# P*V for two key tiles at once on even tiles, projection pieces and slots on odd ones, in a fused attention and mixture-of-experts kernel

## The chip, the cores and the metric

The kernel runs on the eight cores of one Trainium2 chip. The time is in device microseconds (us) of the slowest core, from one launch that does all the work. Each core works by itself: it has half of one sequence's queries (2048 tokens) and all 4096 tokens of that sequence as keys.

## The reference

One layer on x of shape 4 x 4096 x 1024. Attention: 16 heads of 64 columns, queries and keys normalised by their root mean square, scores divided by 8, softmax over 4096 keys, the output of each head times a sigmoid gate, then an output projection. Cut down:

```python
qg = x @ Wq + bq                      # Q (1024 columns) and gate (16)
K = x @ Wk + bk;  V = x @ Wv + bv
Q = _rmsnorm(Q, qn_w);  K = _rmsnorm(K, kn_w)
attn = softmax(einsum('bhqd,bhkd->bhqk', Q, K) / sqrt(64))
out = einsum('bhqk,bhkd->bhqd', attn, V) * sigmoid(gate)[..., None]
x = _layernorm(x + out.reshape(B, N, D) @ Wo + bo)
# then: x = _layernorm(x + shared expert + 2 of 16 routed experts)
```

## The kernel before

The heads go in eight pairs, c = 0 to 7. In a pair there are four blocks of 512 queries with 32 tiles of 128 keys each, so 128 steps, and n counts 1024 steps over all pairs (NIT). A step n consists of:

- **scores** ("s", L450 and L453): two products of K (64 rows each, one head in the upper half of TensorE's rows, one in the lower) with 512 queries, into one of two buffers of psS (n % 2). They wait until the exponential of n - 2 has read that buffer.
- **the exponential** (L584, ScalarE): 128 x 1024 from psS to slot n % 8 of Pring. It waits until P*V and the sum have read that slot.
- **P*V** ("pv", L465 and L467): two products with 64 columns of V each, one head in the left half of TensorE's columns and one in the right, adding up in psO over the 32 key tiles. The first of a block of queries waits for VectorE's copy of psO to Osb (L686).
- **sums for the denominator** ("psum", L699, L709, L714, L719, VectorE): for each four steps a chain of two to four additions over Pring and Psum. After 16 steps the sum goes through a product with ones into psD ("den", L476 and L478). After 32 steps ScalarE takes Ln and Exp of it ("epi1", L592 and L596), and a product spreads the gate ("epi2", L489), which VectorE multiplies in (L729, L732).

The projections of pair c + 1 run inside pair c as pieces: for each of 12 blocks of 512 K or Q columns four pieces of four products ("kq", L505), VectorE's evacuation and square ("kqe", L647 and L652), a product that sums the squares ("ss", L520; VectorE adds it to stats, L661 and L665); for each of eight blocks of V eight pieces of eight products of 128 columns ("vp", L549; evacuation "vpe", L678); and 12 products that spread the norms ("bc", L530 and L532), which VectorE multiplies in (L672). All of them write the two banks of psP, and which bank each takes follows from the order of the steps (`psp_uses`); a step waits until the bank's previous user has been read by VectorE.

In the last pair there is nothing left to project. From step 938 on (42 of the pair) slots of the output projection and the first layer norm run instead: 8 slots for each of 16 tiles of 128 tokens. Each slot has a part of the output product ("wo", two products on the whole array, L841), and beside it, by slot, VectorE's addition and statistics ("p1", "st": L880, L884 to L889), ScalarE's reciprocal root ("sa", L868 and L870), the normalised tile ("xb", L892), its transpose on TensorE ("xt", L851) and copy to x2T ("xe", L897), and the product for the router ("sc", L859; copy L903).

One list, ATT, written by `attention_steps`, sets the order on every engine: each engine walks the list and does its own part of each step, in order, with semaphores between engines. When pieces come is decided by a credit: each step adds PROJ_US / 122 = 0.419 and each piece takes its cost (0.53 a kq, 0.27 an ss or bc, 0.3 a vp), and pieces are issued while the credit is above 0. The evacuation behind a piece costs 0 and is listed when the next piece is due.

GpSimd loads weights by DMA on steps "wload" and "late", and in the last pair adds the output bias to the residual tiles (L786). The expert stages come after ATT.

Of the kernel before, what the change touches and what calls it, by code (L numbers as in the profile page):

```python
# [23 lines left out]
NIT = NP * NQC * KT  # L24
# [11 lines left out]
PROJ_US = 12 * 4 * 0.53 + 24 * 0.27 + 8 * 8 * 0.3  # L36
# [39 lines left out]
def pair_pieces(c):  # L76

    for j in range(12):
        for h in range(4):
            yield 0.53, ("kq", c, j, h)  # L80
            if j >= 1 and h == 1:
                yield 0.27, ("ss", c, j - 1)
        yield 0.0, ("kqe", c, j)
    for h in range(8):
        yield 0.3, ("vp", c, 0, h)
        if h == 3:
            yield 0.27, ("ss", c, 11)
    yield 0.0, ("vpe", c, 0)
    yield 0.0, ("rstd", c)
    for h in range(8):  # L90
        yield 0.3, ("vp", c, 1, h)
    yield 0.0, ("vpe", c, 1)
    for i in range(6):
        for h in range(8):
            yield 0.3, ("vp", c, 2 + i, h)
            if h in (1, 4):
                yield 0.27, ("bc", c, BC_ORDER[2 * i + (h == 4)])
        yield 0.0, ("vpe", c, 2 + i)
    if c + 2 < NP:
        yield 0.0, ("wload", c + 2)  # L100


def ln1_slots():


    for i in range(NT + 2):
        for m in range(8):
            slot = []
            if i < NT:
                slot.append(("wo", i, m // 4, m % 4))  # L110
            if m == 0 and 1 <= i <= NT:
                slot += [("p1", i - 1, 1), ("st", i - 1)]
            if m == 1 and 2 <= i:
                slot.append(("sc", i - 2))
            if m == 2 and 2 <= i:
                slot.append(("se", i - 2))
            if m == 3 and 1 <= i <= NT:
                slot.append(("sa", i - 1))
            if m == 4 and i < NT:
                slot.append(("p1", i, 0))  # L120
            if m == 5 and 1 <= i <= NT:
                slot.append(("xb", i - 1))
            if m == 6 and 1 <= i <= NT:
                slot.append(("xt", i - 1))
            if m == 7 and 1 <= i <= NT:
                slot.append(("xe", i - 1))
            yield slot


def attention_steps():  # L130

    yield ("s", 0)
    pieces, credit = iter(()), 0.0
    slots, given, ready = ln1_slots(), 0, 0
    for n in range(NIT + 10):
        if n + 1 < NIT:
            yield ("s", n + 1)
        if 1 <= n <= NIT:
            yield ("pv", n - 1)
        if n >= 20 and (n - 5) % 16 == 15 and n - 5 < NIT:  # L140
            yield ("den", (n - 5) // 16)
            if (n - 5) % 32 == 31:
                yield ("epi1", (n - 5) // 32)
        if n >= 40 and (n - 9) % 32 == 31 and n - 9 < NIT:
            yield ("epi2", (n - 9) // 32)
        if n % 128 == 0 and n // 128 + 1 < NP:
            pieces, credit = pair_pieces(n // 128 + 1), 0.0
        credit += PROJ_US / 122
        while credit > 0:
            cost, step = next(pieces, (credit, None))  # L150
            credit -= cost
            if step:
                yield step
        if n > 128 * (NP - 1) + 40 and (n - 11) % 32 == 31:
            ready = 32 * ((n - 11) // 32 - NQC * (NP - 1) + 1)
        for _ in range(1 if n < NIT else 2):
            if given < ready:
                given += 1
                yield from next(slots)
        if 1 <= n <= NIT and (n - 1) % 4 == 3:  # L160
            yield ("psum", (n - 1) // 4)
        if n % 128 == 126:
            for _, step in pieces:
                yield step
        if n == 128 * (NP - 1):
            yield ("late",)
    for slot in slots:
        yield from slot
# [14 lines left out]


ATT = list(prolog_steps()) + list(attention_steps())
FFN = list(ffn_steps())

# [1294 lines left out]
```

## Time and profile before

| | |
|---|---|
| median of 3 runs | 1944.51 us (1939.43, 1944.51, 1977.46) |
| profiled execution | 1937.4 us, its span on the slowest core 1935.9 us |
| spans of the eight cores | 1921.5 to 1935.9 us |
| granted TensorE clock, mean of a core | 0.954 to 0.961 |
| busy in the span | TensorE 1634.1 us (84%), ScalarE 1287.0 (66%), VectorE 1215.1 (63%), GpSimd 356.7 (18%) |
| exponentials (L584) | 1024, 1068.4 us busy, 120.3 us of ScalarE idle ahead of them |

The shares are averages over stages with different limits. The attention loop lies between 97 and 1324 us of the span; before it are the projections of the first pair, after it the rest of the first layer norm, the experts and the second layer norm. Times in rows are microseconds from the span's start on the slowest core. A row of the order of instructions gives start, duration, engine, line, operation, tiles and count; what stands in brackets is idle time ahead of it and what ended it. Matmul ends are modelled, so starts are the better measure.

### The profile page before, as it was taken

How to read it: one execution, taken by the hardware profiler on the slowest of the kernel's cores; microseconds unless marked ns; L12 is line 12 of the kernel's file. 1: busy time of each engine (PE TensorE's matmuls, PEld its weight loads, DVE VectorE, ACT ScalarE, POOL GpSimd, SP SyncE). 2: the span in 40 equal slices, each digit the busy share in tenths (PEclk: the TensorE clock that was granted, in tenths of full speed). 3: DMA queues.
4: the chain of work that ended last, by engine and by line, in shares of the span. 5: the costliest groups of instructions: out<-in, count | busy, mean ns of one | idle time of the engine just before them, and what ended most of it. 6: DMA issues, size and time to landing. Idle time of an engine off the chain costs nothing.

```text
span 1935.9 us, 42775 instructions; the slowest of 8 cores (1921.5 to 1935.9 us)
## 1 busy us (share of the span) xinstructions
PE 1634.1 (84%) x14372; PEld 811.0 (42%) x14372; DVE 1215.1 (63%) x1698; ACT 1287.0 (66%) x1405; POOL 356.7 (18%) x298
## 2 busy tenths in 40 slices
PE   4799899889988989899989877886789999999940
PEld 2433423423423433433433421222567667766630
DVE  2477778777778778778778778877663211122237
ACT  0099999999999999999999987773101222222237
POOL 2010000010010010010000043334303344443335
PEclk9899999999999999999999987997899999999975
DMA  9597097097097098088000073003006999992137
GB/s 158 82 106 87 11 110 74 3 111 80 2 107 86 2 100 92 2 94 99 2 2 1 2 161 69 23 23 88 23 13 213 326 327 324 330 309 95 42 112 272
DMA packets 87330, 201.47 MB, mean 104 GB/s; under 512 B 12736, under 2 KB 47936, under 8 KB 77268
## 3 DMA queue, kind: packets, MB, share of 16 engines
q0 software_dynamic: 70384, 160.18, 46.5%
q1 hardware_dynamic: 16740, 38.56, 5.4%
q8 instruction: 128, 2.10, 0.4%
q14 instruction: 78, 0.64, 0.1%
HBM read 273.89 MB, written 79.17 MB: 182 GB/s over the span
## 4 chain that ended last, share of the span: by engine, by line
PE 67%; DVE 13%; issue 10%; ACT 8%; DMA 1%; POOL 1%; DVEq 0%; ACTq 0%; SPq 0%; POOLq 0%
PE psS L1150 14%; PE psO L465 13%; PE psS L450 12%; PE psP L505 7%; ACT Pring L584 5%; PE psP L549 5%; PE psO L1174 4%; DVE Psum L699 3%; PE psD L1174 3%; PE psP L841 2%; DVE Psum L709 2%; PE psP L1162 2%; PE psP L530 1%; DVE Psum L714 1%; DMA bvb<-bv_bc 1%
## 5 line engine op out<-in xcount | busy, mean ns | idle before, releaser
L584 ACT ACTIVATE Pring<-psS,ecol 128x1024 bf16<-128x1024 f32 x1024 | 1068.4, 1115 | 120.3 <-PE psS L453 102.0
L450 PE MATMUL psS<-Q_sb,K_sb 64*128 64x512 bf16 x1024 | 397.9, 389 | 56.7 <-ACT Pring L584 48.9
L465 PE MATMUL psO<-Pring,Vp 128*64 128x512 bf16 x1024 | 417.9, 408 | 8.0 <-DVE Osb L686 7.9
L467 PE MATMUL psO<-Pring,Vp 128*64 128x512 bf16 x1024 | 418.8, 409 | 0.0
L453 PE MATMUL psS<-Q_sb,K_sb 64*128 64x512 bf16 x1024 | 401.9, 393 | 0.0
L699 DVE TENSOR_TENSOR Psum<-Pring 128x2048 bf16<-128x2048 bf16 x256 | 322.5, 1260 | 8.5 <-ACT Pring L584 7.5
L1212 DVE TENSOR_TENSOR hbuf<-psS,sil 128x1024 bf16<-128x1024 f32 x39 | 47.7, 1224 | 333.8 <-PE psS L1150 212.4
L505 PE MATMUL psP<-xT,W_p 128*64 128x512 bf16 x1536 | 232.6, 386 | 7.3 <-DVE stats L665 4.2
L450 PEld LDWEIGHTS psS<-Q_sb,K_sb 64*128 64x128 bf16 x1024 | 94.7, 93 | 341.4 <-issue 312.4
L465 PEld LDWEIGHTS psO<-Pring,Vp 128*64 128x64 bf16 x1024 | 109.1, 107 | 247.1 <-issue 247.1
L709 DVE TENSOR_TENSOR Psum<-Psum 128x1024 bf16<-128x1024 bf16 x256 | 186.9, 730 | 39.5 <-DVE Psum L699 26.0
L549 PE MATMUL psP<-W_p,xT 128*64 128x128 bf16 x4096 | 178.3, 219 | 13.8 <-DVE K_sb L672 10.2
L549 PEld LDWEIGHTS psP<-W_p,xT 128*64 128x64 bf16 x4096 | 156.4, 110 | 56.9 <-issue 21.9
L1192 ACT ACTIVATE sil<-psS 128x1024 bf16<-128x1024 f32 x39 | 39.9, 1024 | 195.8 <-PE psS L1150 157.5
L767 POOL DMA_DIRECT2D W_p<-wqkv x6 | 3.3, 553 | 782.2 <-PE psP L549 696.3
L1200 ACT ACTIVATE eo<-psO 128x512 bf16<-128x512 f32 x62 | 37.0, 597 | 155.9 <-PE psO L1174 155.9
L1150 PE MATMUL psS<-xgT,wB 128*128 128x256 bf16 x992 | 113.5, 273 | 0.1
L1150 PE MATMUL psS<-xgT,wA 128*128 128x256 bf16 x992 | 113.4, 273 | 0.0
L505 PEld LDWEIGHTS psP<-xT,W_p 128*64 128x64 bf16 x1536 | 89.3, 110 | 52.5 <-issue 17.2
L467 PEld LDWEIGHTS psO<-Pring,Vp 128*64 128x64 bf16 x1024 | 109.2, 107 | 0.0
L1150 PEld LDWEIGHTS psS<-xgT,wA 128*128 128x128 bf16 x992 | 97.0, 98 | 17.9 <-issue 0.3
L1150 PEld LDWEIGHTS psS<-xgT,wB 128*128 128x128 bf16 x992 | 97.0, 98 | 11.6 <-issue 0.4
(184 smaller groups left out, 2101.1 us busy)
## 6 DMA issues: line engine op xcount, KB each, us to landing
wg<-w_gate POOLq DMA_DIRECT2D x16, 1024.0 KB, 51.3
wu<-w_up POOLq DMA_DIRECT2D x16, 1024.0 KB, 51.2
wd<-w_down POOLq DMA_DIRECT2D x16, 1024.0 KB, 50.4
eoslot<-eo SPq DMA_DIRECT2D x62, 256.0 KB
xT<-xTc POOLq DMA_DIRECT2D x8, 1024.0 KB, 38.9
xacc<-xkv SPq DMA_DIRECT2D x16, 512.0 KB, 18.9
y<-xacc SPq DMA_DIRECT2D x16, 512.0 KB
W_p<-wqkv POOLq DMA_DIRECT2D x8, 768.0 KB, 8.5
```

The lines of the kernel that those rows point to most:

```text
L450: t.matmul(psS[:, buf * 1024:buf * 1024 + 512], K_sb[wb][0:64, kof:kof + 128], Q_sb[wb][0:64, qof:qof + 512], start=True, stop=True, tile_ ...
L453: t.matmul(psS[:, buf * 1024 + 512:buf * 1024 + 1024], K_sb[wb][64:128, kof:kof + 128], Q_sb[wb][64:128, qof:qof + 512], start=True, stop= ...
L465: t.matmul(psO[0:64, :], Vp[wb][:, vof:vof + 64], Pring[:, pof:pof + 512], start=(kt == 0), stop=(kt == KT - 1), tile_position=(0, 0))
L467: t.matmul(psO[64:128, :], Vp[wb][:, vof + 64:vof + 128], Pring[:, pof + 512:pof + 1024], start=(kt == 0), stop=(kt == KT - 1), tile_posit ...
L505: mm = t.matmul(X[hh:hh + 64, :], W_p[:, woff + d * 128 + hh:woff + d * 128 + hh + 64], xT[:, tcx * 4096 + d * 512:tcx * 4096 + (d + 1) * ...
L549: mm = t.matmul(X[hh:hh + 64, q * 128:(q + 1) * 128], xT[:, tb * 4096 + d * 512 + q * 128 + hh: tb * 4096 + d * 512 + q * 128 + hh + 64], ...
L584: s.activation(Pring[:, slot * 1024:(slot + 1) * 1024], psS[:, buf * 1024:(buf + 1) * 1024], AF.Exp, bias=ecol[:], scale=0.125).then_inc(e ...
L699: v.tensor_tensor(Psum[:, 0:2048], Pring[:, po:po + 2048], Pring[:, po + 2048:po + 4096], ALU.add).then_inc(psum1_done, 1)
L709: v.tensor_tensor(Psum[:, to * 1024:(to + 1) * 1024], Psum[:, 0:1024], Psum[:, 1024:2048], ALU.add).then_inc(psum2_done, 1)
L1150: mm = t.matmul(psS[:, part * 1024 + mc * BLK:part * 1024 + (mc + 1) * BLK], w[:, d * M + mc * 128:d * M + (mc + 1) * 128], rows, start=(d ...
L1174: mm = t.matmul(psE[hh][:], hbuf[k % 2][:, mc * BLK + tl * 128:mc * BLK + (tl + 1) * 128], wD[r][:, mc * D + hh * 512:mc * D + (hh + 1) * ...
L1212: v.tensor_tensor(hbuf[k % 2][:], psS[:, 1024:2048], sil[k % 2][:], ALU.mult).then_inc(h_done, 1)
```

## The change

Only `attention_steps` changes. P*V of the steps n - 2 and n - 1 is listed together behind the scores of each even n, and none behind those of an odd n. The credit grows by twice as much on odd n (0.838) and by nothing on even n. In the last pair two slots are given on odd n and none on even n; past the last step two on each as before. The sums, the denominator and gate products keep their places in the list, which are all on even n (psum on n divisible by 4, den on n % 16 = 4, epi2 on n % 32 = 8). Banks of psP follow the new order by themselves.

```diff
     for n in range(NIT + 10):
         if n + 1 < NIT:
             yield ("s", n + 1)
-        if 1 <= n <= NIT:
+        if n > 0:
+            if n % 2 == 0 and n <= NIT:
+                yield ("pv", n - 2)
+                yield ("pv", n - 1)
+        elif n >= 1:
             yield ("pv", n - 1)
...
         if n % 128 == 0 and n // 128 + 1 < NP:
             pieces, credit = pair_pieces(n // 128 + 1), 0.0
-        credit += PROJ_US / 122
+        credit += n % 2 * PROJ_US / 61
         while credit > 0:
...
-        for _ in range(1 if n < NIT else 2):
+        for _ in range(n % 2 * 2 if n < NIT else 2):
             if given < ready:
```

## Rows read from the trace of the kernel before

**Rows 1.** Busy time by stretch: stretch, length, then busy us by engine, clock, DMA.

```profile
538.10:686.40 148.30, 133.53 (x1274) 54.53 (x1272) 115.66 (x156) 138.18 (x139) 7.22 (x11) 1.00 0.57 64
...
1131.50:1323.20 191.70, 154.37 (x844) 46.52 (x844) 152.91 (x188) 144.33 (x155) 66.51 (x22) 0.88 0.28 65
...
1131.50:1197.50 66.00, 43.49 (x190) 11.20 (x190) 52.70 (x37) 48.94 (x49) 36.26 (x14) 0.72 0.71 155
1197.50:1318.50 121.00, 106.18 (x625) 33.75 (x626) 96.11 (x144) 91.12 (x102) 30.25 (x8) 0.97 0.05 18
```

**Rows 2.** TensorE in order of time, end of an inner pair, no pieces.

```profile
682.09 0.37 PE L450 MATMUL psS<-Q_sb,K_sb 64*128 64x512 bf16 x1 [0.28 <-ACT Pring L584]
...
683.10 0.37 PE L450 MATMUL psS<-Q_sb,K_sb 64*128 64x512 bf16 x1 [0.28 <-ACT Pring L584]
```

**Rows 3.** TensorE in order of time, a block with one K piece.

```profile
550.83 0.39 PE L450 MATMUL psS<-Q_sb,K_sb 64*128 64x512 bf16 x1
...
551.14 0.40 PE L465 MATMUL psO<-Pring,Vp 128*64 128x512 bf16 x1
...
551.38 0.60 PE L505 MATMUL psP<-xT,W_p 128*64 128x512 bf16 x4
551.91 0.39 PE L450 MATMUL psS<-Q_sb,K_sb 64*128 64x512 bf16 x1
```

**Rows 4.** ScalarE in order of time, the exponentials of the same block.

```profile
551.43 2.20 ACT L584 ACTIVATE Pring<-psS,ecol 128x1024 bf16<-128x1024 f32 x2 [0.90 <-PE psS L453]
```

**Rows 5.** ScalarE in order of time, the exponential ahead of 683.10.

```profile
681.82 2.14 ACT L584 ACTIVATE Pring<-psS,ecol 128x1024 bf16<-128x1024 f32 x2
```

**Rows 6.** ScalarE in order of time, Ln and the next exponential.

```profile
1188.52 0.59 ACT L592 ACTIVATE lnD<-psD 128x512 f32<-128x512 f32 x1
...
1189.79 1.10 ACT L584 ACTIVATE Pring<-psS,ecol 128x1024 bf16<-128x1024 f32 x1
```

**Rows 7.** Waits of TensorE, 538.1 to 686.4: total us, times, longest.

```profile
PE psD L476 <- DVE Psum L719: 1.9, 4, 0.8
PE psP L549 <- DVE K_sb L672: 1.4, 1, 1.4
PE psP L520 <- DVE ksq L652: 1.4, 2, 1.0
PE psO L465 <- DVE Osb L686: 1.1, 4, 0.4
PE psP L505 <- DVE stats L665: 0.6, 1, 0.6
...
PE psP L489 <- DVE stats L661: 0.6, 1, 0.6
```

**Rows 8.** TensorE in order of time, a block with one slot.

```profile
1201.23 0.40 PE L465 MATMUL psO<-Pring,Vp 128*64 128x512 bf16 x1
...
1201.57 0.61 PE L841 MATMUL psP<-Wo_s,OgT 128*128 128x512 bf16 x2
1202.11 0.39 PE L450 MATMUL psS<-Q_sb,K_sb 64*128 64x512 bf16 x1
```

**Rows 9.** VectorE in order of time, tile 112 of the pair.

```profile
670.60 0.69 DVE L672 TENSOR_TENSOR Q_sb<-Q_sb,psP 128x512 bf16<-128x512 bf16 x1 [2.30 <-PE psP L532]
```

**Rows 10.** TensorE in order of time, tile 36 of the pair.

```profile
582.72 0.38 PE L520 MATMUL psP<-ksq,sel_s 128*64 128x512 bf16 x1 [0.96 <-DVE ksq L652]
```

**Rows 11.** VectorE in order of time, a chain of four and the evacuation behind.

```profile
577.61 1.22 DVE L699 TENSOR_TENSOR Psum<-Pring 128x2048 bf16<-128x2048 bf16 x1
...
581.13 0.75 DVE L647 TENSOR_SCALAR K_sb<-psP,bk_cs 128x512 bf16<-128x512 f32 x1
```

**Rows 12.** TensorE in order of time, last pair, lower clock.

```profile
1168.63 0.60 PE L450 MATMUL psS<-Q_sb,K_sb 64*128 64x512 bf16 x1
...
1169.74 0.60 PE L450 MATMUL psS<-Q_sb,K_sb 64*128 64x512 bf16 x1
```

**Rows 13.** Waits of TensorE, 1197.5 to 1318.5.

```profile
PE psP L841 <- DVE x2T L897: 12.7, 8, 2.7
```

## The prediction

> **What bounds the kernel now.** I read the time of the cores, then each engine's busy time by stretch, then the order of single instructions in a few stretches, then the waits. The attention loop is eight pairs of heads with 128 key tiles each. Of an inner pair's 148.3 us ScalarE is busy 138, TensorE 134 and VectorE 116 [rows 1]: no engine is far ahead of the others.
>
> Where ScalarE sets the pace, score products and so exponentials follow each other at 1.01 us [rows 2]. The scores have two buffers: scores start, 0.60 us later the exponential starts [rows 3, 4], and 1.28 us after that start the scores two tiles on may start [rows 2, 5]. The round is 1.88 us in the 2.01 of two tiles, so scores may be 0.13 us late and no more. From one score product to the next TensorE may therefore take 1.01 + 0.13 = 1.14 us; what is over that is lost on ScalarE.
>
> ScalarE's own need in a pair is 128 x 1.01 = 129, and four times Ln and Exp for the denominators (1.27 us from the start of Ln to that of the next exponential [rows 6]) = 5: 134 us. So 14 of the 148 us are lost. The waits of TensorE for VectorE in this pair are 1.9, 1.4, 1.4, 1.1, 0.6 and 0.6 us, 7.0 together [rows 7]; much of the rest is TensorE's own work, with a block of 1.09 us wherever a piece of projection stands in it [rows 3].
>
> The last pair takes 191.7 us, in two parts [rows 1]: 66 us with no pieces, TensorE's granted clock 0.72 on average and VectorE slow beside GpSimd's additions; then 121 us with the slots, where VectorE is busy 96, TensorE 106 and ScalarE 91.
>
> **The change, part by part.**
>
> *Seams.* Scores to P*V takes 0.31 us, P*V to a K or Q piece 0.24, the piece and back to scores 0.53 [rows 3]. A seam is a change of how the array is tiled: P*V to the output product, which has one, takes 0.34 [rows 8], so a seam is 0.10. That leaves 0.43 for the piece's two passes, 0.215 each; scores to P*V has a seam too, P*V to a piece none. A block today is 0.31 + 0.24 + 0.53 = 1.08. Afterwards an even block is scores and two P*V: 0.31 + 0.24 + 0.34 = 0.89 (the last with a seam). An odd block with two pieces is 0.31 + 0.43 + 0.53 = 1.27. The two come to 2.16, as today: each block still has one seam in and one out. Nothing is removed in pairs 0 to 6 except in the last two or three odd blocks of a pair, which hold no piece, and there ScalarE sets the pace anyway: 0.
>
> On P*V behind P*V the row and a rule differ. Four products of a piece with four weight loads start behind P*V in 0.24 us, with all 128 rows in use on both sides [rows 3]: their weights came in behind running products. The Trainium skill ("TensorE: Matmul & The Clock Gate", section "Part 3: Packing small matmuls") says that a weight load overlaps running products only where the row group differs, which by that rule would cost each second P*V its load of about 0.1 us. The sum goes by the row; the other case is rival C.
>
> *Blocks over 1.14 us.* By the credits (0.838 every second tile against 0.419 every tile) some 20 odd blocks of a pair hold two K or Q pieces. Each is 1.27 - 1.14 = 0.13 late: 2.6 us. Today runs of 1.08 lose some 0.8. Added: 1.8 us. A V piece streams half the columns of a K or Q piece, 0.22 us; three in one block are 0.31 + 3 x 0.22 + 0.10 = 1.07, which fits. The denominator product (8 in a pair) and the gate product (4) stand on tiles divisible by four and now have no piece beside them: 0.89 + 0.22 = 1.11 instead of 1.30, and 1.3 instead of about 1.5. Removed: 8 x 0.16 + 4 x 0.17, 2.0 us.
>
> *Waits relieved.* P*V of a new block of queries waits for the copy of psO, 1.1 us in four waits [rows 7]; it now comes one tile later: all gone. The denominator product waits 1.9 us; it now stands 0.24 later, and pieces that stood in VectorE's queue ahead of the sum (a broadcast product on tile 112 kept VectorE idle for 2.30 us [rows 9], a square sum on tile 64) go behind it: 1.5 gone. The square sum on tile 36 waited 0.96 us [rows 10] and moves to 37: 1.2 of 1.4 gone, with that of tile 13. The K/Q piece that waits 0.6 moves from tile 44 to 45: gone. Of the gate product's 0.6 some 0.2, and of the broadcast products' waits, too small for the rows shown, 0.5. The one wait of 1.4 for a V piece (tile 107) stays where it is. Together 5.1 us.
>
> *Waits added.* VectorE takes its queue in order. The sums over exponentials start on tiles divisible by four and last 3.52 us as a chain of four, and some 0.8 less for each operation fewer [rows 11]. Pieces on the tile behind now always stand behind it. The evacuation of K piece 2 moves from tile 16, ahead of a chain of four, to 17, behind it: 0.3 + 3.52 + 1.59 (evacuation to square sum [rows 10, 11]) = 5.4 us after block 16 begins, and TensorE is there at 3.4: 2.0 us late. K piece 9, the same behind a chain of three: 1.2. V piece 0 on tile 67 needs the bank of a square sum that is now behind a chain of four and the copy of psO: 1.2. V piece 7 on 115 behind a broadcast on 113: 0.9. Two smaller ones: 0.6. Together 5.9; bounds 0 (each a delay that another already made) and 7.
>
> Sum for a pair: 1.8 - 2.0 - 5.1 + 5.9 = +0.6, within what I can't resolve of 0. I take 0 for seven pairs, with ends of -5.3 (none of the added waits binds) and +4.5 a pair (the added ones bind, and of the relief only the psO copy and the blocks of the denominator and gate come).
>
> *Last pair, no pieces.* At the lower clock (1.2 GHz) a block of scores and one P*V takes 1.11 [rows 12]; a second P*V streams for twice 0.215, so an even block is 1.54. With a long even block the way round is scores, 0.8 to the exponential, 1.0 to the next, 1.28, and the block of 1.54: 4.6 for four tiles against 4.4 today. Some 8 groups of four: +1 us (0 to +4).
>
> *Last pair, slots.* A block today is 0.31 + 0.34 + 0.54 = 1.19 us [rows 3, 8], with a third seam between P*V and the output product. Two become 0.89 + 1.30 = 2.19 instead of 2.38: 43 odd tiles have slots, 43 x 0.19 = 8 us less. The output product waits 12.7 us in this stretch for VectorE's copy of x2T [rows 13]. Its reader moves from the second tile behind the chain of sums to the third: 5 of it go. VectorE is the floor: per eight tiles it needs some 10.9 us with the gaps between dependent operations, and has 121 / 79 x 8 = 12.2 today (121 us for 79 tiles). So -13 us, with ends of 0 (VectorE's order holds it) and -20.
>
> What hides the lateness of P*V by one tile: the exponentials have eight slots, and their release is late by one of eight. If that cover were gone, each exponential would wait up to 1 us. Loads on GpSimd's and the sync queue hang on pieces that come within a tile of where they did: 0. The stages behind attention keep their order: 0.
>
> Sum: 0 + 1 - 13 = -12 on the 1937.4 us of the profiled execution: 1925. The median shown, 1944.51, stands 7 above it, through one of three runs at 1977; the other two are 2 and 7 above. I forecast 1927.
>
> **Rivals.** *A, slower: VectorE's order.* Place: the odd tiles right behind the sums. Price as above, +4.5 a pair, x 7 = +31, with -12 for the last pair: 1957; if the slots gain nothing too, 1969. It decides from +1.7 a pair on (12 / 7). For it: VectorE has chains of 3.52 us and TensorE 1.14 us of room; two pieces in one block meet a full bank together. Against it: the 7.0 us of such waits today are there with the pieces spread evenly. *B, the coupling loosens:* relief comes and the added waits overlap with it: -5.3 x 7 - 12 = -49, 1888. For it: TensorE has an even block with 0.25 us to spare before each odd one; against it: lost time on ScalarE is not caught up. *C, a seam between two P*V:* a seam's 0.10 in each even block. At 0.99 it fits in 1.14, but with 1.27 it makes 2.26 for two tiles: some 33 x 0.10 = 3.3 a pair in the K and Q part, +23, with the slots' gain down by 4: 1937 + 23 - 8 = 1952. Against it: [rows 3]. This is what the rule of the Trainium skill named above would give. That the change does nothing in pairs 0 to 6 and little in the last is inside my forecast's own range.
>
> **Numbers.** Forecast 1927 (own range 1912 to 1942): 0.50. A: 0.25. B: 0.15. C: 0.10. The range 1890 to 1962 leaves out half of B and some 0.1 of A. A measurement of this kernel tells about 2% (39 us) from no change: under 1906 lies B, 0.15, with 0.01 of the forecast; over 1983 the far end of A, 0.05.
>
> **What would show it.** Even blocks of 0.89 and odd ones of 1.27 in the K/Q part (C: 0.99). No wait of P*V for the psO copy. The square sum of K piece 2 (tile 19) about 2 us late on the squares. Pairs at 147 to 150 us; 152 or more is A, under 144 B. The slots' stretch at 2.2 us for two tiles and some 108 instead of 121. Wrong is the forecast if the pairs move by over 3 us either way, or if the granted clock of the last pair changes.

## The result and the profile after

The changed kernel is slower: a ratio of 1.0127 to the kernel before, 95% interval 1.0089 to 1.0166. Its profiled execution took 1964.0 us where that of before took 1937.4; the span is 1962.5 instead of 1935.9. The forecast of 1927 was wrong, in its sign too. (On this chip many executions fall into a state with a lower clock on one die; the ratio leaves them out, which is why it and not the median is used.)

Busy time by stretch, pair 3 (the fourth, the same as in rows 1) and the slots of the last pair, changed kernel, the columns as in rows 1 (stretch, length, then TensorE, its weight loads, VectorE, ScalarE, GpSimd, clock, DMA):

```profile
555.40:708.30 152.90, 133.88 (x1272) 50.62 (x1272) 116.14 (x156) 138.63 (x140) 7.35 (x12) 0.99 0.54 62
1228.90:1349.10 120.20, 108.17 (x666) 36.24 (x664) 100.48 (x155) 95.42 (x110) 34.06 (x8) 0.93 0.05 19
```

The pair takes 152.9 us where it took 148.3 [rows 1], with the same work on every engine: 133.9 and 133.5 us on TensorE, 116.1 and 115.7 on VectorE. From the starts of the exponentials, pair 0 is 7.5 us longer (152.8 for 145.3) and the six inner ones 2.4 to 5.0, in all 33.0. In the last pair the tiles without slots take 63.7 us instead of 62.5 and those with slots 120.2 instead of 129.2. What follows attention takes 613.4 instead of 612.2. The sum, 33.0 + 1.2 - 9.0 + 1.2 = 26.4, is the difference of the spans (26.6) to within 0.2.

Waits of TensorE in pair 3, changed kernel (total us, times, longest):

```profile
PE psS L454 <- ACT Pring L588: 5.1, 7, 1.2
PE psP L524 <- DVE ksq L656: 4.6, 5, 1.6
PE psP L553 <- DVE stats L669: 2.3, 1, 2.3
PE psP L553 <- DVE K_sb L676: 1.4, 1, 1.4
PE psD L480 <- DVE Psum L723: 0.9, 2, 0.5
PE psP L553 <- DVE Q_sb L676: 0.7, 1, 0.7
```

Against rows 7: no wait for the psO copy any more, 0.9 us instead of 1.9 at the denominator product, but 4.6 instead of 1.4 at the product that sums squares and a new wait of 2.3 us at a V piece. With the smaller ones (0.6, 0.5, 0.4, 0.3) it is 11.7 us behind VectorE, where rows 7 with 0.3 more had 7.3. The difference of 4.4 is near the 4.6 that the pair is longer by. Not all of that need be the waits themselves: the granted clock falls more often in the changed kernel, which is taken up at the end.

Here is how such a wait arises. First TensorE, then VectorE, changed kernel, tiles 16 to 19 of pair 3:

```profile
576.53 0.37 PE L454 MATMUL psS<-Q_sb,K_sb 64*128 64x512 bf16 x1
...
576.85 1.05 PE L509 MATMUL psP<-xT,W_p 128*64 128x512 bf16 x8
577.84 0.39 PE L454 MATMUL psS<-Q_sb,K_sb 64*128 64x512 bf16 x1
...
578.16 0.40 PE L469 MATMUL psO<-Pring,Vp 128*64 128x512 bf16 x1
...
578.40 0.38 PE L469 MATMUL psO<-Pring,Vp 128*64 128x512 bf16 x1
...
578.72 0.39 PE L454 MATMUL psS<-Q_sb,K_sb 64*128 64x512 bf16 x1
...
580.68 0.38 PE L524 MATMUL psP<-ksq,sel_s 128*64 128x512 bf16 x1 [1.57 <-DVE ksq L656]
```

```profile
575.55 1.22 DVE L703 TENSOR_TENSOR Psum<-Pring 128x2048 bf16<-128x2048 bf16 x1 [0.29 <-ACT Pring L588]
576.88 0.69 DVE L713 TENSOR_TENSOR Psum<-Psum 128x1024 bf16<-128x1024 bf16 x1
577.68 0.69 DVE L718 TENSOR_TENSOR Psum<-Psum 128x1024 bf16<-128x1024 bf16 x1
578.47 0.69 DVE L723 TENSOR_TENSOR Psum<-Psum 128x1024 bf16<-128x1024 bf16 x1
579.08 0.75 DVE L651 TENSOR_SCALAR K_sb<-psP,bk_cs 128x512 bf16<-128x512 f32 x1
580.00 0.42 DVE L656 TENSOR_TENSOR ksq<-K_sb 128x512 bf16<-128x512 bf16 x1 [0.17 <-DVE K_sb L651]
```

The last part of K piece 2 was issued on tile 15. Its evacuation (L651) is listed when the next piece is due, now on tile 17, behind the chain of four that tile 16 has started. TensorE is at the product of squares 1.57 us before VectorE.

The even block has the length that was forecast: scores to P*V 0.32, P*V to P*V 0.24, the second to the next scores 0.32, together 0.88 (577.84 to 578.72). The odd block with two pieces ahead of it takes 1.31 (576.53 to 577.84), a little more than the 1.27 forecast.

### The profile page after: what moved, and what is told of

It is laid out like the page before. It is cut to its first block, busy times and chain, and to the rows that moved or that the text cites. A ratio compares the mean times of both kernels' runs of the same rounds, so it can differ in the third digit from the quotient of the medians.

```text
span 1962.5 us, 42775 instructions; the slowest of 8 cores (1941.7 to 1962.5 us)
## 1 busy us (share of the span) xinstructions
PE 1634.1 (83%) x14372; PEld 781.6 (40%) x14372; DVE 1216.0 (62%) x1698; ACT 1288.7 (66%) x1405; POOL 359.5 (18%) x298
## 4 chain that ended last, share of the span: by engine, by line
PE 54%; DVE 20%; issue 13%; ACT 10%; DMA 1%; POOL 1%; DVEq 1%; ACTq 0%; SPq 0%; POOLq 0%
PE psS L1154 14%; PE psS L454 8%; ACT Pring L588 8%; PE psO L469 7%; DVE Psum L703 7%; PE psP L509 5%; PE psP L553 5%; PE psO L1178 4%; DVE Psum L713 3%; PE psD L1178 3%; PE psP L1166 2%; PE psP L845 2%; DVE Psum L718 2%; PE psP L534 1%; DVE K_sb L651 1%
## 5 line engine op out<-in xcount | busy, mean ns | idle before, releaser
L588 ACT ACTIVATE Pring<-psS,ecol 128x1024 bf16<-128x1024 f32 x1024 | 1069.0, 1116 | 142.0 <-PE psS L457 120.2
L471 PE MATMUL psO<-Pring,Vp 128*64 128x512 bf16 x1024 | 328.3, 403 | 0.0
L469 PE MATMUL psO<-Pring,Vp 128*64 128x512 bf16 x1024 | 328.2, 403 | 0.0
L713 DVE TENSOR_TENSOR Psum<-Psum 128x1024 bf16<-128x1024 bf16 x256 | 189.9, 742 | 40.6 <-DVE Psum L703 26.7
L553 PE MATMUL psP<-W_p,xT 128*64 128x128 bf16 x4096 | 165.2, 223 | 34.5 <-DVE stats L669 16.1
L553 PEld LDWEIGHTS psP<-W_p,xT 128*64 128x64 bf16 x4096 | 133.4, 111 | 82.7 <-issue 75.0
L469 PEld LDWEIGHTS psO<-Pring,Vp 128*64 128x64 bf16 x1024 | 71.5, 109 | 122.2 <-issue 122.2
L509 PEld LDWEIGHTS psP<-xT,W_p 128*64 128x64 bf16 x1536 | 75.4, 110 | 82.2 <-issue 55.8
L718 DVE TENSOR_TENSOR Psum<-Psum 128x1024 bf16<-128x1024 bf16 x128 | 90.6, 708 | 13.6 <-DVE Psum L713 0.5
```

Source lines behind the costliest of these rows:

```text
L469: t.matmul(psO[0:64, :], Vp[wb][:, vof:vof + 64], Pring[:, pof:pof + 512], start=(kt == 0), stop=(kt == KT - 1), tile_position=(0, 0))
L471: t.matmul(psO[64:128, :], Vp[wb][:, vof + 64:vof + 128], Pring[:, pof + 512:pof + 1024], start=(kt == 0), stop=(kt == KT - 1), tile_posit ...
L509: mm = t.matmul(X[hh:hh + 64, :], W_p[:, woff + d * 128 + hh:woff + d * 128 + hh + 64], xT[:, tcx * 4096 + d * 512:tcx * 4096 + (d + 1) * ...
L553: mm = t.matmul(X[hh:hh + 64, q * 128:(q + 1) * 128], xT[:, tb * 4096 + d * 512 + q * 128 + hh: tb * 4096 + d * 512 + q * 128 + hh + 64], ...
L588: s.activation(Pring[:, slot * 1024:(slot + 1) * 1024], psS[:, buf * 1024:(buf + 1) * 1024], AF.Exp, bias=ecol[:], scale=0.125).then_inc(e ...
L713: v.tensor_tensor(Psum[:, to * 1024:(to + 1) * 1024], Psum[:, 0:1024], Psum[:, 1024:2048], ALU.add).then_inc(psum2_done, 1)
```

## The experiments

Ratios are to the kernel before, with their 95% intervals. "A pair" is the median of the six inner pairs (1 to 6) on the slowest core, from exponential to exponential: 148.2 us before, 152.7 in the changed kernel; of this the K/Q part (67 tiles) takes 77.0 and 79.4, the V part 71.1 and 73.1. The cores of one execution differ in this median by 0.7 to 1.0 us (148.1 to 149.1 before, 152.4 to 153.1 changed), so less than that between two kernels says little.

Two theories are told apart. Theory A is rival A: pieces and evacuations stand behind chains of sums in VectorE's queue. Theory T is TensorE's own: odd blocks with two pieces are over its room of 1.14 us.

**E1 and E2, the change in two parts.** E1 has it in the last pair alone, E2 in pairs 0 to 6 alone.

```diff
-        if n > 0:
+        if n > 128 * (NP - 1):            # E2: 0 < n <= 128 * (NP - 1)
             if n % 2 == 0 and n <= NIT:
                 yield ("pv", n - 2)
                 yield ("pv", n - 1)
-        elif n >= 1:
+        elif 1 <= n <= NIT:
             yield ("pv", n - 1)
...
-        credit += n % 2 * PROJ_US / 61    # E2 keeps this line
+        credit += PROJ_US / 122
...
-        for _ in range(n % 2 * 2 if n < NIT else 2):    # E1 keeps this line
+        for _ in range(1 if n < NIT else 2):
```

> P*V for two tiles and two slots on odd tiles in the last pair alone; pairs 0 to 6 as before the change. Both theories: pairs 0 to 6 stay at 148 us, the slots' part takes 118 to 120 us instead of 129, the whole some 9 us (0.5%) less than the kernel before. If the last pair's gain came only from its later start or from the clock, it is not there: no difference.

> The change in pairs 0 to 6 alone, the last pair as before. Both theories: pairs of 152 to 153 us instead of 148, the slots' part at 129, the whole some 34 us (1.8%) slower than the kernel before. If the loss belongs to the meeting of the two orders at the start of the last pair, it is under 10 us.

E1: 0.9963 (0.9941 to 0.9985). E2: 1.0174 (1.0122 to 1.0225). One pair and the slots in E1, then one pair in E2, busy time by stretch:

```profile
688.80:836.70 147.90, 133.60 (x1274) 54.78 (x1272) 115.56 (x156) 138.21 (x140) 7.20 (x11) 1.00 0.56 64
1195.90:1316.30 120.40, 106.67 (x666) 36.35 (x666) 100.84 (x155) 95.30 (x111) 32.90 (x8) 0.94 0.05 19
```

```profile
554.30:707.00 152.70, 134.17 (x1272) 50.57 (x1270) 116.09 (x156) 138.41 (x139) 6.75 (x11) 0.99 0.54 61
```

The two parts add up to the whole: -0.4% and +1.7%. The last pair alone is a gain, the pairs with projection are the loss.

**E5 and E6, VectorE relieved of the sums.** The kernel before and the changed one, each addition of the sums cut to 64 columns, with Psum set to 1 at the start. The rest of the sums is left out, so the denominators and the output are not the layer's; only the times are of use.

```diff
-                    v.tensor_tensor(Psum[:, 0:2048], Pring[:, po:po + 2048],
-                                    Pring[:, po + 2048:po + 4096],
+                    v.tensor_tensor(Psum[:, 0:64], Pring[:, po:po + 64],
+                                    Pring[:, po + 2048:po + 2112],
                                     ALU.add).then_inc(psum1_done, 1)
...
```

> The kernel before with every addition of the denominator sums cut to 64 columns (the rest of the sums is left out; the semaphores and the order are the same): VectorE is nearly free. Both theories: a pair falls from 148 to 136 to 139 us (ScalarE's 134, the rest TensorE's blocks over the room).

> The changed kernel with the same cut of the sums (64 columns of each). Theory A (VectorE's order): a pair takes as long as in the kernel before with the cut, within 1 us, since the added time was waiting for VectorE. Theory T (blocks with two pieces are over TensorE's room): a pair is still 3 us or more longer than there.

E6 as a whole: 0.9529 (0.9481 to 0.9576). E5 gave no ratio, so the pairs of core 0 are compared, in both. VectorE's busy time falls from 116 to 57 us a pair. Pair 3, busy time by stretch, E5 and then E6:

```profile
519.80:661.60 141.80, 130.99 (x1274) 54.19 (x1272) 57.32 (x156) 137.22 (x139) 7.20 (x12) 1.00 0.58 66
```

```profile
522.00:663.80 141.80, 130.65 (x1272) 49.97 (x1272) 57.53 (x156) 136.98 (x139) 7.20 (x12) 1.00 0.57 66
```

The six inner pairs take 141.3 to 141.8 us in E5 and 141.2 to 142.0 in E6, with a median of 141.6 in both: without the sums the two orders are equally fast. (On the other cores the medians are 141.6 to 143.0 in E5 and 141.5 to 141.7 in E6. Pair 0 alone still takes 1.8 us more in E6, 140.7 for 138.9.) Theory T falls as the cause of the 4.5 us: what the long odd blocks cost is given back, within some tenths of a us, by the lighter blocks and the relieved psO copy. (The waits for VectorE that are left are 1.7 us in E5, 1.1 of it for the psO copy, and 1.3 in E6.) The expectation of 136 to 139 was missed by both; TensorE's and ScalarE's own coupling costs more than I had counted, alike in both orders.

**E4, the evacuation at once.** The changed kernel, with the K/Q evacuation listed right behind the last product:

```diff
             if step:
                 yield step
+            if step and step[0] == "kq" and step[3] == 3:
+                yield next(pieces)[1]
```

> The changed kernel with the evacuation of each K or Q piece listed right behind its last product, not when the next piece is due; it then stands ahead of a chain that starts on the tile behind. Theory A: the waits for squares (4.6 us in a pair) fall to about 2 and a pair takes 150 to 151.5 us. Theory T: pairs stay at 152 to 153.

E4: 1.0004 (0.9983 to 1.0026), from 1.0127. A pair falls to 149.4 us, the K/Q part from 79.4 to 76.2, which is less than before the change. Wait for the squares in pair 3, then the evacuation and chain of tiles 15 and 16, VectorE in order of time, E4:

```profile
PE psP L526 <- DVE ksq L658: 1.5, 2, 0.8
```

```profile
564.40 0.75 DVE L653 TENSOR_SCALAR K_sb<-psP,bk_cs 128x512 bf16<-128x512 f32 x1 [0.33 <-PE psP L511]
565.33 0.42 DVE L658 TENSOR_TENSOR ksq<-K_sb 128x512 bf16<-128x512 bf16 x1 [0.17 <-DVE K_sb L653]
565.67 1.22 DVE L705 TENSOR_TENSOR Psum<-Pring 128x2048 bf16<-128x2048 bf16 x1
```

The evacuation now stands ahead of the chain. The chain starts later for it, 1.34 us behind the scores of its block (564.33) where it was 0.02 in the changed kernel (575.53), but its reader does not wait longer: the denominator product waits 0.9 us in both. The wait for squares falls from 4.6 to 1.5. Of the intervals between exponentials in pair 4 those behind tiles 20, 48 and 60 (2.57, 1.88 and 1.70 us in the changed kernel) are gone, the others stay (tile 68: 3.45 and 3.44). This is 3.3 of the 4.5 us, by one line of the list.

**E11, one chain moved.** E4, with the chain of sums of tile 64 behind the pieces of tile 65:

```diff
-        if 1 <= n <= NIT and (n - 1) % 4 == 3:
+        if 1 <= n <= NIT and (n - 1) % 4 == 3 and n % 128 != 64:
             yield ("psum", (n - 1) // 4)
+        if n % 128 == 65:
+            yield ("psum", (n - 2) // 4)
```

> The changed kernel with K/Q evacuations listed at once (e4), and one chain of sums of each pair, that of tile 64, moved behind the pieces of tile 65. Theory A: the wait of V piece 0 on tile 67 (2.3 us, the longest of a pair), which needs the bank of the square sum on 65, falls to under 0.5; the denominator product of tile 68 then waits 0.5 to 1.2. A pair 147.8 to 148.8 us instead of 149.5. If something else than this bank makes the gap, 149.5.

E11: 0.9912 (0.9889 to 0.9935), faster than both kernels. A pair takes 147.9 us, the V part 71.5 instead of E4's 73.3. Against the kernel before, the seven pairs together are only level (1035.1 us for 1034.8): the gain lies in the slots' part (121.9 for 129.2) and in what follows attention (605.1 for 612.2, as in E1 with 606.2), where the order was not changed and which I can't explain. Waits of TensorE in pair 3, E11:

```profile
PE psS L458 <- ACT Pring L592: 5.9, 8, 1.3
PE psD L484 <- DVE Psum L727: 2.0, 3, 1.2
PE psP L528 <- DVE ksq L660: 1.5, 2, 0.8
PE psP L557 <- DVE K_sb L680: 1.4, 1, 1.4
PE psP L557 <- DVE Q_sb L680: 0.7, 1, 0.7
```

The wait for the bank of the square sum (stats) is gone, and the denominator product waits 2.0 us instead of 0.9: a chain has been moved, so its own reader pays 1.1 of the 2.3. In the changed kernel the case reads so, VectorE in order of time, tiles 64 to 67 of pair 3:

```profile
633.32 0.69 DVE L690 CAST Osb<-psO 128x512 bf16<-128x512 f32 x1 [1.59 <-PE psO L471]
633.93 1.22 DVE L703 TENSOR_TENSOR Psum<-Pring 128x2048 bf16<-128x2048 bf16 x1
...
637.45 0.67 DVE L669 SCALAR_TENSOR_TENSOR stats<-psP,stats 24x512 f32<-24x512 f32 x1
```

and TensorE there:

```profile
638.37 0.47 PE L553 MATMUL psP<-W_p,xT 128*64 128x128 bf16 x8 [2.29 <-DVE stats L669]
```

VectorE stands idle for 1.59 us for the psO copy, which waits for the second P*V of the two; the chain behind it is late by that, and so is the square sum that frees the bank.

**E3, all chains moved.** The changed kernel, each chain one tile on, behind the pieces of the odd tile:

```diff
-        if 1 <= n <= NIT and (n - 1) % 4 == 3:
-            yield ("psum", (n - 1) // 4)
+        if 1 < n <= NIT + 1 and n % 4 == 1:
+            yield ("psum", (n - 2) // 4)
```

> The changed kernel with the chain of sums moved one tile on, behind the pieces of that odd tile in VectorE's queue; TensorE's blocks keep their sizes. Theory A (VectorE's order: pieces stand behind a chain that has just started): TensorE's waits for VectorE in a pair fall from 11.7 us to 7 or less and a pair takes 148 to 150 us instead of 152.7. Theory T (blocks of 1.27 us with two pieces are over the 1.14 us of room): pairs stay within 1 us of 152.7.

E3: 1.0232 (1.0204 to 1.0259), slower than the changed kernel, against what theory A was said to expect. Waits of TensorE in pair 3, E3:

```profile
PE psS L454 <- ACT Pring L588: 7.5, 15, 1.2
PE psD L480 <- DVE Psum L723: 6.5, 6, 2.0
PE psP L524 <- DVE ksq L656: 0.7, 1, 0.7
```

The wait for squares fell from 4.6 to 0.7, as the order says, but the denominator product, left on its tile, waits 6.5 instead of 0.9. The slots' part went from 120 to 132 us as well. A pair takes 153.6 us, which taken alone would have spoken for theory T. It shows that each chain has two readers, one on either side, and that moving all of them gives to one what it takes from the other.

**E7, V evacuations at once too.** E4's line for both:

```diff
-            if step and step[0] == "kq" and step[3] == 3:
+            if step and (step[0], step[-1]) in (("kq", 3), ("vp", 7)):
```

> The changed kernel with the evacuations of K, Q and V pieces all listed right behind the last product. Theory A: the K/Q part as with those of K and Q alone (76 us), the V part falls from 73.4 to 71.5 to 73, a pair 148 to 149 us, the whole 0.3 to 0.7% faster than before. Theory T: as with K and Q alone, 149.5.

E7: 0.9995 (0.9977 to 1.0012), a pair of 149.3, the V part 73.1 us. No more than E4: the V part does not wait for V's own evacuation.

**E8, E1 with the evacuations at once.** E1 and E7 together.

> Pairs 0 to 6 in the order of before, the last pair in the new one, and all evacuations listed right behind the last product. Theory A: in the old order an evacuation is listed one tile late at most and stands ahead of the chain in three tiles of four, so it gains little: pairs 147 to 148.5 us, the whole 0.4 to 0.8% faster than before. If lateness of the evacuation cost as much in the old order as in the new one, pairs fall to 145.

E8: 0.9976 (0.9943 to 1.0009), a pair of 149.1 where E1 has 148.1. Over all eight cores the medians are 149.1 and 148.5, and the K/Q part 77.5 and 77.0, so the difference is about as large as that between cores. In the old order listing the evacuation at once gains nothing; whether it costs something stays open.

**E9 and E10, one half of the change each.** E9 keeps P*V in twos and issues pieces on every tile; E10 keeps P*V on every tile and issues pieces and slots on odd ones.

```diff
-        credit += n % 2 * PROJ_US / 61
+        credit += PROJ_US / 122           # E9, from the changed kernel
```

> The changed kernel with the pieces of projection back on every tile; P*V stays in twos, the slots on odd tiles. Theory A (pieces on odd tiles fall behind the chains in VectorE's queue): TensorE's waits for VectorE in a pair fall from 11.7 to 5 to 7 us; against it an even block with a K/Q piece is 1.32 us, 0.18 over the room, some 25 times. A pair 149 to 152 us. Rival P (P*V in twos costs the time): 152 to 153.

> Pieces and slots on odd tiles alone, P*V behind each tile's scores as before. Theory A: the waits are those of the changed kernel, 11 to 13 us in a pair, and the odd blocks grow to 1.51 us: a pair 153 to 157 us. Rival P: 148 to 149, as before the change.

E9: 1.0002 (0.9928 to 1.0075), a pair of 149.3. E10: 1.0165 (1.0127 to 1.0202), a pair of 155.0. P*V in twos alone costs 1.1 us a pair, the pieces on odd tiles alone 6.8, both together 4.5: the loss is the pieces', and P*V in twos takes some of it back. Waits of TensorE in pair 3, E10:

```profile
PE psS L450 <- ACT Pring L584: 11.1, 23, 1.5
PE psP L520 <- DVE ksq L652: 2.4, 4, 1.2
PE psO L465 <- DVE Osb L686: 2.0, 4, 0.6
```

With the smaller ones they are 9 us behind VectorE, not the 11 to 13 expected, and so only 1.7 more than before the change, while the pair is 6.8 longer. An odd block with two pieces takes 1.53 us here (567.25 to 568.78). That speaks for the size of the blocks here; no run has E10 without the sums, so it is not shown.

**E12, the new order for the K/Q part alone.** Tiles 1 to 66 of pairs 0 to 6 and the last pair in the new order, with E4's line; the rest in the old.

```diff
+        paired = 1 <= n % 128 <= 66 or n > 128 * (NP - 1)
...
+        credit += n % 2 * PROJ_US / 61 if paired else PROJ_US / 122
```

> In pairs 0 to 6 the new order with K/Q evacuations at once for the tiles to 66 (K/Q part), the old order for the rest (V part); the last pair in the new order. By the parts: 76.1 of e4 and 71.1 of before come to 147.2 us a pair, with the last pair's 9 us the whole is 0.7 to 0.9% faster than before. If the two parts pass lateness on to each other, 148 to 149 a pair and 0.4%.

E12: 0.9976 (0.9946 to 1.0006). The K/Q part took 77.9 us, not E4's 76.2, and a pair 148.9. Tile 0, in the old order, issues one piece, so all later pieces meet other tiles than in E4, and other chains: in pair 4 there are now intervals of 3.20 and 2.61 us behind tiles 37 and 44, where E4 has 2.46 and none over 1.5. A part of an order is not worth in another place what it was worth in its own.

## Why the prediction was wrong

**What bounds the kernel** was read too simply. The three engines' figures were right, but E5 shows that without the sums a pair takes 141.6 us, not near the 134 that I gave as ScalarE's need. Of the 14 us called lost, 7.6 are there without the sums. One omission is known: ScalarE also takes Ln and Exp of the norms once a pair, 1.3 us. The rest I haven't taken apart.

**Seams and blocks** were right in the main. An even block takes 0.88 us (0.89 forecast), and the blocks' cost and relief about cancel (1.8 against 2.0 forecast; E5 and E6 with the same median). Two errors in the cost offset each other: the list has 14 odd blocks a pair with two K or Q pieces and not some 20, and each takes 1.31 us and not 1.27, so 14 x 0.17 = 2.4 us, by estimate, stands for the 2.6 reckoned. That is luck.

**Waits relieved and waits added** is the step that failed. Forecast was -5.1 + 5.9 = +0.8 us a pair; measured +4.4, of it 3.0 relieved and 7.4 added. Of the relief, the psO copy (1.1) and the K/Q piece (0.6) came whole, the denominator product gave 1.0 of 1.5, the gate product 0.3; the broadcast products, which were to lose 0.5, wait longer. The product of squares was to lose 1.2 of its 1.4 and gain 3.2 in two waits; it has 4.6 in five. The long one on tile 19 is 1.6 (forecast 2.0) and is of the kind that was named, as is K piece 9's on tile 59 (0.8, forecast 1.2). But tiles 13, 37 and 47 wait as well (0.65, 0.80 and 0.77), where I had put relief or nothing. The V piece on tile 67 waits 2.3, forecast 1.2: VectorE's idle time ahead of the psO copy was left out. I had costed each evacuation behind a chain as if VectorE were otherwise on time. Then I took 0 for a sum of +0.6, though the added waits and the relief were both unsure and the engine's order spoke for one side. The sum also has no term for the clock in pairs 0 to 6: it fell 6 to 8 times there on each core of the changed kernel and 1 to 4 times before, in the profiled executions. On the cores shown pair 1 has no fall in either kernel and is 4.2 us longer, so of the 4.5 the most is not the clock.

**The last pair.** Tiles without slots: +1.2 us, forecast +1. Slots: -9.0 on the slowest core, forecast -13. The seams' 8 us are there. An even and an odd block with two slots take 2.17 together (1236.81 to 1238.98, forecast 2.19). The wait for x2T was to fall from 12.7 by 5 and fell to 11.1. The same stretch before, all tiles with slots:

```profile
1194.50:1323.70 129.20, 114.38 (x668) 35.99 (x666) 103.32 (x156) 98.02 (x110) 30.25 (x8) 0.96 0.05 17
```

The forecast counted 121 us of it. VectorE is busy 100.5 of 120.2 us where it was 103.3 of 129.2, and the mean granted clock is 0.93 where it was 0.96. The median over the eight cores went from 129.0 to 117.9, closer to the forecast than the slowest core shows.

**The rivals.** A (VectorE's order, +4.5 a pair, 1957) is what happened, in place and mechanism, and its price of +4.5 a pair is what was measured. The price agrees partly by luck: A set 5.9 of added waits against 1.1 of relief, where 7.4 stand against 3.0. It had a chance of 0.25. The profiled time is above A's 1957, because pair 0 lost 7.5 and the slots gained 9 instead of 13. The 1964 lie in the part of A beyond the range's 1962. C (a seam between two P*V) did not occur: 0.24 us from one to the next, with all 128 rows in use in both. By the rule of the Trainium skill ("TensorE: Matmul & The Clock Gate", "Part 3: Packing small matmuls") that a weight load overlaps only where the row group differs, the second's weights would not have overlapped; the trace does not agree. The same section also lets a load for the background weight buffer go ahead of running products, and with that the trace agrees. B, that the added waits overlap with the relief, is refuted by the 11.7 us of waits and pairs of 152.7.

What is open: why pair 0 lost 3 us more than the others (1.8 of it without the sums too), whether E8's 0.6 us a pair are real, and what the waits of E11 that are left (2.0, 1.5, 1.4, 0.7) are worth.

## What to carry to other kernels

When work is gathered on every second step, look at each other engine's queue, not only at the one that was tidied: an operation of cost 0 that is listed "when the next piece is due" moves with the next piece, and here it moved behind a chain of 3.5 us. List an evacuation where its input is done. And where three engines are each busy 78 to 93% [rows 1], the price of an order is in which of two readers stands behind which chain; a cut that takes most of one kind of work off an engine (E5 and E6) tells in two runs whether that work is the cause.

## What the runs showed of the hardware

After the longest wait the granted clock often falls, and the next block pays for it. Busy time by stretch, changed kernel, before and after the wait that ends at 638.37:

```profile
630.00:638.10 8.10, 5.91 (x41) 1.76 (x39) 6.03 (x10) 6.86 (x7) 0.00 (x0) 1.00 0.54 88
638.10:641.50 3.40, 3.13 (x24) 1.09 (x26) 2.93 (x5) 1.66 (x2) 0.00 (x0) 0.57 0.00 0
```

The clock is at its upper level (2.4 GHz) until the wait and mostly at the lower (1.2 GHz) in the 3.4 us behind it, and P*V then follows P*V at 0.42 us:

```profile
639.31 0.63 PE L469 MATMUL psO<-Pring,Vp 128*64 128x512 bf16 x1
...
639.73 0.63 PE L469 MATMUL psO<-Pring,Vp 128*64 128x512 bf16 x1
```

In the kernel before the clock fell once between the first pair's begin and the last pair (846.4, in pair 5, which took 149.2 us where its neighbours took 147.8 and 148.1). In the changed one it fell six times on the core shown, four of them within about 1 us of the start that ended the 2.3 us wait of the first V piece, which each of the seven pairs has. Pairs 1 and 5 had no fall and took 152.1 and 151.6 us, the other inner ones 152.6 to 153.2. So a long wait can cost somewhat more than its own length. It is not what made the loss: E10's core fell once in the seven pairs, and its pair is 155.0 us.
